# The third expert stage on 256 slots per expert, with rows exchanged by indirect transfers

## Chip, cores and metric

One core of a Trainium2 chip runs the whole program. The metric is the device time in microseconds of one execution; lower is better. Several executions are made and their median is quoted. The profile is of one further execution. Engines are called as in the profile: PE (TensorE), DVE (VectorE), ACT (ScalarE), POOL (GpSimd), SP (SyncE).

## The reference, cut to what matters

Eight phases follow one another on 4 sequences of 256 tokens of width 128 (1024 tokens): attention A0, experts F0, attention A1, experts F1, attention A2, attention A3, experts F2, attention A4, and after them a six-layer stack. The change touches F2, the second half of this block:

```python
h2 = layernorm(x, ln2_g, ln2_b)
flat = h2.reshape(-1, d)                       # N = 1024 tokens, d = 128
capacity = int(math.ceil(CAPF * N / E))        # 2.0 * 1024 / 8 = 256
gates = jax.nn.softmax(flat @ Wgate, -1)
_, top_inds = jax.lax.top_k(gates, TOPK)       # two of eight experts
mask = jnp.zeros((N, E), dtype=bool).at[jnp.arange(N)[:, None], top_inds].set(True)
pos = jnp.cumsum(mask.astype(jnp.int32), axis=0) * mask - 1
keep = (pos < capacity) & mask
...
exp_in = jnp.zeros((E, capacity, d)).at[e_flat, p_eff].set(flat[t_flat], mode='drop')
hmid = jax.nn.gelu(jnp.einsum('ecd,edf->ecf', exp_in, W1) + b1[:, None, :], approximate=False)
exp_out = jnp.einsum('ecf,efd->ecd', hmid, W2) + b2[:, None, :]
gate = gates[t_flat, e_flat] * kp
moe = jnp.zeros((N, d)).at[t_flat].add(exp_out[e_flat, p_g] * gate[:, None])
return x + moe
```

Each of the eight experts has W1 of 128x512 and W2 of 512x128. All arithmetic here is float32.

## The kernel before

The tokens lie in eight tiles of 128 tokens (NT = 8), token on the partition, width 128 in the free direction. Each engine has its own program, which runs through the phases in the same order; engines meet by semaphores (`wait_ge`, `then_inc`). The order of each engine's work is written out by hand. On DVE `issue` is an instruction without a wait and `link` one that the next waits for.

F2 goes like this. DVE normalises the rows to `hn`; PE transposes them into PSUM and ACT scales them into `hA` (128 x 1024, width on the partition). PE makes the logits (line 1468), DVE turns them into shares, finds the two chosen experts of each token (lines 1757 to 1781), makes running counts over the tiles (line 1787), and PE adds the counts within a tile by a product with a triangle of ones (lines 1481 and 1482). DVE compares with the capacity (line 1790) and keeps `wsel`, the gate of each token for each expert, zero where it was not chosen or not kept. PE transposes `wsel` (line 1485), multiplies it with the biases b2 (line 1490), and DVE copies that to the accumulator `acc` (line 1804).

Then every expert is applied to all 1024 tokens. For an expert and a half of 512 tokens, `hidden` (line 1440) makes four 128x512 products of W1 with `hA`, ACT applies Gelu to each with its bias (line 1962) into `hm`, `outputs` (line 1454) makes for each of four token tiles four products with the chunks of W2 into one PSUM bank, and DVE adds each tile of it, weighted by `wsel`, to `acc` (line 1818). PE runs `hidden` of the first expert ahead of the counting product, while DVE still looks for the chosen experts. At the end DVE adds `z` (line 1842) and puts the gated sum into `x` (line 1843), after which phase A4 normalises `x`. In the profile a float32 product shows as two PE instructions.

SP issues every DMA of the kernel: `load_expert` (lines 1167 and 1168) loads two experts ahead into the two halves of `W1` and `W2`. After the last expert of F2 it goes straight on to `last_sync`, which loads the vectors and the first layer's weights of the six-layer stack (lines 539 to 552). POOL does nothing until that stack.

Of the kernel before, what the change touches and what calls it, by code (L numbers as in the profile page):

```python
# [15 lines left out]
ALU = mybir.AluOpType  # L16
# [3 lines left out]
BF16 = mybir.dt.bfloat16  # L20
I32 = mybir.dt.int32
U8 = mybir.dt.uint8
ds = bass.ds
# [28 lines left out]
def shape_tables():  # L52
# [143 lines left out]
def packed(tables, names, rows=P):  # L196

    at, n = {}, 0
    for name in names:
# [11 lines left out]

ONE = 1
ARENA = 45056
F_NAMES = ["c_ident", "c_flip", "c_head", "c_cos8", "c_sin8", "c_rot8", "c_rotary", "c_densel",
           "c_spread", "c_first", "c_shift", "c_carry"]
B_NAMES = ["c_ident", "c_flip", "c_selmax", "c_causal", "c_causalT", "c_band", "c_bandT", "c_upto", "c_ones"]
# [31 lines left out]
def program(nc, t, out, at_f, at_b):  # L248
    ctx = ExitStack()
    with ctx:  # L250
# [21 lines left out]
        def carve(shape, dt=F32):  # L272

            n = int(np.prod(shape[1:])) * (4 if dt in (F32, I32) else 2 if dt == BF16 else 1)
# [88 lines left out]
        b2e = [carve([E, D]) for i in range(2)]  # L363
        pick = carve([E, 2, P])
        qm_i = carve([P, NT], I32)
        km_w = acc.rearrange("p t d -> p (t d)")[:, 0:B * S // 4].bitcast(I32)
# [6 lines left out]


        end = used[0]
        used[0] = bias_at
        wqk = carve([P, 2 * INNER])
# [105 lines left out]
        acc_done = sem("acc_done", "dve")  # L483
        stored = sem("stored")
        lt_psum = sem("lt_psum", "pe")
        xs_ready = sem("xs_ready", "act")
# [652 lines left out]
        def _(sp):  # L1139
# [17 lines left out]
            def load_expert(p, e, par):  # L1157
# [8 lines left out]
                else:  # L1166
                    sp.dma_start(W1[:, par, :], t[f"w1_{m}"][ds(e, 1)].rearrange("e d f -> d (e f)")).then_inc(w_loaded[par], 16)
                    sp.dma_start(W2[:, par, :, :], t[f"w2_{m}"][ds(e, 1)].rearrange("e (c p) d -> p (e c) d", p=P)).then_inc(w_loaded[par], 16)

            for p in phases:  # L1170
                if p in MOE:
                    m = MOE[p]
                    if m == 1:
                        sp.wait_ge(zeroed, ONE + 1)
                    else:
                        sp.wait_ge(x_ready, ONE + 4 * {F0: 1, F2: 4}[p])
                    for e in range(2):
# [28 lines left out]
        def _(pe):  # L1206
# [173 lines left out]
            def attention(p):  # L1380
# [38 lines left out]
                project_outputs(p, B - 1)  # L1419

            def experts(p):
                m = MOE[p]
# [48 lines left out]
                per, base = W_COUNTS[m]  # L1471
                if m != 1:

# [14 lines left out]
                if m != 1:  # L1488
# [3 lines left out]
                    last.then_inc(b2_psum, 1)  # L1492
                pe.wait_ge(acc_zero, ONE + m + 1)

                def turn(u, more):
# [34 lines left out]
        def _(dve):  # L1530
# [44 lines left out]
            def front(p, parts=(0, 1)):  # L1575

                for part in parts:
# [9 lines left out]
                    dve.sem_inc(hn_ready, 1)  # L1587

            issue(v.memset(mT[:], 0.0))
            for i in range(3):  # L1590
# [4 lines left out]
            settle()  # L1595

            for a in range(2):
                dve.wait_ge(relb_psum, ONE + a + 1)
# [145 lines left out]
            def experts(p):  # L1744
# [28 lines left out]
                for k in range(1 if p == F0 else 2):  # L1773

                    link(v.tensor_reduce(top, key, AX.X, ALU.max))
                    link(v.tensor_tensor(hit, key, wide, ALU.is_ge))
# [5 lines left out]
                if p == F2:  # L1782
# [10 lines left out]
                dve.sem_inc(w_ready, 1)  # L1793
                dve.wait_ge(wT_psum, ONE + m + 1)
                for a in range(2):
# [9 lines left out]
                settle()  # L1805
                dve.sem_inc(acc_zero, 1)  # L1806

                def add(e, half):
# [31 lines left out]
                dve.wait_ge(acc_done, ONE + 16 * m + 17)  # L1840
                if p == F2:
                    link(v.tensor_tensor(acc, acc, z, ALU.add))
                link(v.scalar_tensor_tensor(x[:], acc, tgate[:, GATE[p]:GATE[p] + 1], x[:], ALU.mult, ALU.add))
# [14 lines left out]
        def _(act):  # L1858
# [80 lines left out]
            def experts(p):  # L1939
# [3 lines left out]
                act.wait_ge(ge_in, ONE + m + 1)  # L1943
                a_(gt[:, 2], gt[:, 1], ACT.Exp).then_inc(ge_out, 1)
                with act.Fori(0, E // 2) as u:
                    for par in range(2):
# [26 lines left out]
        @block.gpsimd  # L1973
        def _(pool):
            for s in started["pool"]:
                pool.sem_inc(s, 1)
            last_pool(pool)

# [26 lines left out]
```

## Time and profile before

| what | value |
|---|---|
| time, median of 3 runs | 2537.63 us (2533.67 to 2549.89) |
| profiled execution, its own time | 2533.02 us |
| its span, first to last instruction | 2531.2 us |
| PE busy, share of the span | 88% |
| DVE, ACT, POOL busy | 53%, 38%, 15% |
| mean granted TensorE clock | 0.927 of full |

The span is 1.8 us shorter than the execution's own time. A busy share is a mean over stages with different limits, so a stage is read from its own stretch of the chain of waits and of the timeline. Clock 1.00 is 2.4 GHz and 0.50 is 1.2 GHz.

### The profile page before, as it was taken

What the parts mean: (1) busy time and instruction counts of PE and PEld (TensorE: products, weight loads), DVE (VectorE), ACT (ScalarE), POOL (GpSimd) and SP (SyncE); (2) the same over time, 40 slices, a digit from 0 to 9 for tenths busy, and PEclk for the clock granted to TensorE, in tenths of its full rate; (3) what the DMA queues carried; (4) which work ended last, traced back from release to release, by engine and by line L of the source; (5) the groups of instructions that cost most, each with busy time, mean ns of one, the idle gap of its engine ahead of it and who ended that gap; (6) DMA issues with size and microseconds to landing.
All of it is one profiled execution on the core that took longest, in us unless ns stands there. A gap on an engine that the chain in (4) does not pass through costs nothing.

```text
span 2531.2 us, 54636 instructions
## 1 busy us (share of the span) xinstructions
PE 2229.7 (88%) x21974; PEld 1350.5 (53%) x21974; DVE 1346.3 (53%) x3256; ACT 955.0 (38%) x1799; POOL 390.8 (15%) x100
## 2 busy tenths in 40 slices
PE   4978967799799688997959999999999999999996
PEld 1336734355334334672326666666666666666665
DVE  6552156333433544215546766676666667666762
ACT  0323424121122122341334545554554455455542
POOL 0000000000000000000022332333234223323330
PEclk9998959799799777897989999999999999999998
DMA  7000000000000000120000000000000000000000
GB/s 204 1 17 22 29 1 1 26 26 17 1 1 1 1 1 6 33 85 1 1 1 2 19 10 21 2 27 20 2 27 20 3 27 19 3 27 19 2 2 9
DMA packets 37744, 46.67 MB, mean 18 GB/s; under 512 B 4592, under 2 KB 32192, under 8 KB 36464
## 3 DMA queue, kind: packets, MB, share of 16 engines
q1 hardware_dynamic: 37488, 43.11, 5.7%
q8 instruction: 178, 2.92, 0.5%
q14 instruction: 78, 0.64, 0.1%
HBM read 42.52 MB, written 0.59 MB: 17 GB/s over the span
## 4 chain that ended last, share of the span: by engine, by line
PE 80%; DVE 10%; ACT 4%; issue 4%; DMA 1%; SPq 1%; DVEq 0%; POOL 0%; ACTq 0%; POOLq 0%
PE single L622 7%; PE double L1454 6%; PE double L693 5%; PE mixed L711 5%; PE single L1280 4%; PE mixed L746 3%; PE double L652 3%; PE double L1321 3%; PE double L668 3%; PE mixed L1348 3%; PE single L1276 3%; PE double L689 2%; PE single L1440 2%; PE double L1440 2%; PE double L722 2%
## 5 line engine op out<-in xcount | busy, mean ns | idle before, releaser
L1115 POOL TENSOR_TENSOR arena<-arena 128x2048 f32<-128x2048 f32 x48 | 217.8, 4537 | 1990.7 <-DVE arena L874 1990.7
L1664 DVE TENSOR_REDUCE mx<-single 128x2 f32<-128x512 f32 (+1 forms) x320 | 208.0, 664 | 179.6 <-PE single L1280 177.1
L1914 ACT ACTIVATE arena<-double 128x1024 f32<-128x1024 f32 (+1 forms) x160 | 148.5, 982 | 299.5 <-PE double L1329 299.4
L622 PE MATMUL single<-arena 128*128 128x512 f32 x384 | 213.1, 638 | 5.0 <-DVE arena L874 3.8
L1050 ACT ACTIVATE arena<-double 128x288 f32<-128x288 f32 x384 | 136.8, 408 | 188.0 <-PE double L701 187.7
L1119 POOL TENSOR_TENSOR arena<-arena 128x2048 f32<-128x2048 f32 x48 | 172.8, 3622 | 77.3 <-DVEq L885 77.3
L873 DVE TENSOR_TENSOR arena<-single,arena 128x512 f32<-128x512 f32 x192 | 132.1, 688 | 86.5 <-ACT arena L1025 79.2
L1454 PEld LDWEIGHTS double<-arena 128*128 128x128 f32 x1408 | 166.4, 197 | 14.4 <-issue 14.2
L1454 PE MATMUL double<-arena 128*128 128x128 f32 x1408 | 166.9, 281 | 3.5 <-DVEq L1806 3.5
L1025 ACT ACTIVATE arena<-single 128x512 f32<-128x512 f32 x192 | 114.9, 598 | 119.6 <-PE single L622 119.6
L1280 PE MATMUL single<-arena 32*128 32x256 bf16 (+1 forms) x640 | 142.3, 311 | 11.3 <-DVEq L1657 6.0
L693 PE MATMUL double<-arena 64*128 64x160 f32 (+1 forms) x1536 | 147.9, 310 | 2.7 <-issue 2.7
L693 PEld LDWEIGHTS double<-arena 64*128 64x128 f32 x1536 | 110.8, 186 | 48.7 <-issue 48.7
L1818 DVE SCALAR_TENSOR_TENSOR arena<-double,arena 128x128 f32<-128x128 f32 x128 | 36.0, 344 | 184.1 <-PE double L1454 184.1
L874 DVE TENSOR_TENSOR arena<-single,arena 128x512 f32<-128x512 f32 x192 | 130.7, 681 | 0.0
L711 PE MATMUL mixed<-arena 128*64 128x160 f32 (+1 forms) x1536 | 126.3, 295 | 1.6
L711 PEld LDWEIGHTS mixed<-arena 128*64 128x64 f32 x1536 | 91.7, 136 | 50.8 <-issue 22.3
L878 DVE TENSOR_REDUCE arena<-arena 128x32 f32<-128x2048 f32 x48 | 109.4, 2281 | 3.2 <-DVE arena L937 0.8
L1348 PE MATMUL mixed<-arena 128*32 128x256 f32 (+1 forms) x1280 | 86.3, 418 | 24.1 <-DVE arena L1682 23.9
L1040 ACT ACTIVATE arena<-double 128x512 f32<-128x512 f32 x192 | 99.4, 603 | 17.0 <-PE double L652 16.4
L1280 PEld LDWEIGHTS single<-arena 32*128 32x128 bf16 x640 | 39.0, 97 | 124.3 <-issue 93.1
L652 PE MATMUL double<-cf,arena 128*128 128x128 f32 x768 | 94.1, 277 | 11.4 <-POOL arena L1119 11.4
(268 smaller groups left out, 3934.5 us busy)
## 6 DMA issues: line engine op xcount, KB each, us to landing
arena<-in_w SPq DMA_DIRECT2D x32, 256.0 KB
arena<-relb_line SPq DMA_DIRECT2D x2, 3072.0 KB, 22.0
arena<-in_l_wqkv SPq DMA_DIRECT2D x6, 1024.0 KB, 5.0
arena<-in_l_wqkv SPq DMA_DIRECT2D x6, 512.0 KB, 3.6
arena<-in_l_wo SPq DMA_DIRECT2D x6, 512.0 KB, 3.9
arena<-in_w SPq DMA_DIRECT2D x16, 176.0 KB
arena<-in_l_w SPq DMA_DIRECT2D x6, 384.0 KB, 3.1
arena<-in_cb SPq DMA_DIRECT2D x1, 2000.0 KB
```

The costliest lines, as they stand in the source:

```text
L622: mm(bank[k % 2], xsT[:, j * P:j * P + P], wqk[:, 512 * c:512 * c + 512], start=True, stop=True).then_inc(pj_psum, 1)
L652: last = nc.tensor.transpose(turn_bank[k % 4][:, i * P:i * P + P], t2[:, j, LH * h:LH * h + P], ident)
L693: mm(tiles[u][:, c0:c0 + q1 - q0], KT3[rows_, i, WIN + q0:WIN + q0 + P], QT3[rows_, i, q0:q1], start=False, stop=False, skip_group_check=True)
L711: last = mm(M[i % 2][64 * u:64 * u + 64, q0:q1], V3[:, kt, LH * h:LH * h + LH], pr[:, u, c0:c0 + q1 - q0], start=kt == 0, stop=True, skip_ ...
L1050: a_(P3[:, i, u, :], score_bank[h % 3][:, 0:288], ACT.Exp, scale=8.0).then_inc(p3_ready, 1)
L1115: gp.tensor_tensor(t1[:, j, :], t1[:, j, :], t2[:, j, :], ALU.add).then_inc(pool_step, 1)
L1119: gp.tensor_tensor(t2[:, j, :].rearrange("p (h d) -> p h d", d=LH), t1[:, j, :].rearrange("p (h d) -> p h d", d=LH), rn[:, j, :, None].bro ...
L1280: last = mm(tile[:, u, :], QJb[rows_, 2 * (hp % 2) + u, qt * P:qt * P + P], kTb[rows_, keys], start=p == A1, stop=True, skip_group_check=True)
L1348: last = mm(M[j % 2][32 * k:32 * k + 32, queries], Vaug[b % 3][:, kt, 4 * k + j, :], probs[:, 2 * jp + kt, k, (j % 2) * S + queries.start: ...
L1454: last = mm(bank[4 + half][:, n * D:n * D + D], hm[:, half, c, n * P:n * P + P], w, start=c == 0, stop=c == nf - 1, skip_group_check=True)
L1664: v.tensor_reduce(mx[:, qt, 2 * hp:2 * hp + 2], bank[i % 2].rearrange("p (h k) -> p h k", h=2)[:, :, seen_keys(p, qt)], AX.X, ALU.max).the ...
L1914: a_(probs[:, s, 2 * d:2 * d + 2, :].rearrange("p k (h q) -> p (k h) q", h=2)[:, :, queries], double[d][:].rearrange("p k (h q) -> p (k h) ...
```

## The change

F2 no longer applies every expert to all tokens. Each expert has 256 slots, 2048 rows in all, in the HBM tensor `slots_in` (2048 spare rows behind them take what is not kept). DVE works out for each token and each of its two choices the row of its slot. POOL writes the rows of `hn` there by 16 indirect transfers of 128 rows of 512 bytes each (`exchange`). SP loads the slots in four DMAs, PE transposes them, ACT scales them, and each expert's products run over its own 256 slots. DVE copies the results, SP stores them to `slots_out`, and POOL fetches both results of each token by 16 more indirect transfers, which wait for all four stores. DVE adds them to `acc`, weighted.

The weights are loaded four experts ahead, from the end of A2 on. PE's `hidden` of the first expert ahead of the counting product is gone. `slots_in` is filled with zeros once, by one DMA near the start. The loads of `last_sync` wait for A4's first sequence. Two small tables come with the constants.

```diff
+    c["c_slot"] = np.broadcast_to(2 * P * np.arange(E, dtype=np.float32) - 1, (P, NT, E)).reshape(P, NT * E)
+    spare = SLOTS + np.arange(2)[None, :, None] * B * S + np.arange(NT)[None, None, :] * P + r[:, None, None]
+    c["c_spare"] = spare.reshape(P, 2 * NT)
...
         def last_sync(sp):
-            sp.wait_ge(x_ready, ONE + 12)
+            sp.wait_ge(x_ready, ONE + 17)
...
+        def exchange(pool):
+            gp = nc.gpsimd
+            pool.wait_ge(slots_zero, 16)
+            pool.wait_ge(slots_ready, ONE + 1)
+            for k in range(2):
+                for n in range(NT):
+                    gp.indirect_dma_start(t["slots_in"], bass.IndirectOffsetOnAxis(ap=to_slot[:, k, n:n + 1], axis=0),
+                                          hn[:, n, :], None).then_inc(scattered, 16)
+            pool.wait_ge(outputs_stored, 64)
+            for k in range(2):
+                for n in range(NT):
+                    gp.indirect_dma_start(back[:, k, n, :], None, t["slots_out"],
+                                          bass.IndirectOffsetOnAxis(ap=from_slot[:, k, n:n + 1], axis=0)).then_inc(gathered[2 * k + n // 4], 16)
...
+            sp.wait_ge(zero_ready, ONE + 1)
+            sp.dma_start(t["slots_in"][0:SLOTS].rearrange("(n p) d -> p n d", p=P),
+                         zero[:, None, :].broadcast_to([P, SLOTS // P, D])).then_inc(slots_zero, 16)
...
+            def slots():
+                sp.wait_ge(x_ready, ONE + 12)
+                for e in range(4):
+                    load_expert_x(e)
+                sp.wait_ge(scattered, 16 * 2 * NT)
+                for i in range(4):
+                    sp.dma_start(slots_in[:, 4 * i:4 * i + 4, :],
+                                 t["slots_in"][512 * i:512 * i + 512].rearrange("(n p) d -> p n d", p=P)).then_inc(slots_loaded[i], 16)
+                for i in range(2):
+                    for e in (2 * i + 4, 2 * i + 5):
+                        sp.wait_ge(yx_psum, ONE + e - 3)
+                        load_expert_x(e)
+                    store_outputs(i)
+                store_outputs(2)
+                store_outputs(3)
...
+                def turn_slots(e):
+                    pe.wait_ge(slots_loaded[e // 2], 16)
+                    pe.wait_ge(xex_ready, ONE + max(e - 1, 0))
+                    for j in range(2):
+                        last = nc.tensor.transpose(bank[e % 2][:, j * P:j * P + P], slots_in[:, 2 * e + j, :], ident)
+                    last.then_inc(xt_psum, 1)
...
+                    for c in range(4):
+                        mm(bank[2 + 2 * (e % 2) + c // 2][:, c % 2 * S:c % 2 * S + S], W1x[e % 4][:, c * P:c * P + P], xex[:, e % 2, :],
+                           start=True, stop=True).then_inc(hx_psum, 1)
...
+                    for j in range(2):
+                        for c in range(4):
+                            last = mm(M[e % 2][:, j * D:j * D + D], hmx[:, e % 2, c, j * P:j * P + P], W2x[e % 4][:, c, :],
+                                      start=c == 0, stop=c == 3, skip_group_check=True)
+                    last.then_inc(yx_psum, 1)
+                turn_slots(0)
+                turn_slots(1)
+                hidden(0)
+                for e in range(E):
+                    if e + 1 < E:
+                        hidden(e + 1)
+                    if e + 2 < E:
+                        turn_slots(e + 2)
+                    outputs(e)
...
-                if m != 1:
+                if p == F0:
                     pe.wait_ge(w_loaded[0], base + per)
                     for half in range(2):
                         hidden(0, half, 0)
...
+                    place = gt[:, 2]
+                    link(v.tensor_tensor(place, M[1][:, 0:NT * E].rearrange("p (t e) -> p t e", e=E),
+                                         f("c_slot").rearrange("p (t e) -> p t e", e=E), ALU.add))
...
+                    link(v.tensor_tensor(place, place, pos, ALU.mult))
+                    for what, to in ((place, chosen_at), (pos, kept), (wsel, weight)):
+                        link(v.tensor_tensor(picked, gt[:, 6:8], what[:, None, :, :].broadcast_to([P, 2, NT, E]), ALU.mult))
+                        link(v.tensor_reduce(to, picked, AX.X, ALU.add))
+                    spare = f("c_spare").rearrange("p (k t) -> p k t", k=2)
+                    issue(v.tensor_copy(from_slot, chosen_at))
+                    link(v.tensor_tensor(kept, kept, spare, ALU.mult))
+                    link(v.tensor_tensor(kept, spare, kept, ALU.subtract))
+                    link(v.tensor_tensor(kept, kept, chosen_at, ALU.add))
+                    link(v.tensor_copy(to_slot, kept))
+                    dve.sem_inc(slots_ready, 1)
...
+                    for e in range(E):
+                        dve.wait_ge(yx_psum, ONE + e + 1)
+                        v.tensor_copy(slots_out[:, 2 * e:2 * e + 2, :], M[e % 2][:, 0:2 * D].rearrange("p (n d) -> p n d", d=D)).then_inc(yx_done, 1)
+                    for i in range(4):
+                        k, half = i // 2, i % 2
+                        dve.wait_ge(gathered[i], 64)
+                        for n in range(4 * half, 4 * half + 4):
+                            issue(v.scalar_tensor_tensor(acc[:, n, :], back[:, k, n, :], weight[:, k, n:n + 1], acc[:, n, :],
+                                                         ALU.mult, ALU.add))
...
+                    for e in range(E + 1):
+                        if e < E:
+                            act.wait_ge(xt_psum, ONE + e + 1)
+                            act.wait_ge(hx_psum, ONE + 4 * max(e - 1, 0))
+                            a_(xex[:, e % 2, :], bank[e % 2][:, 0:S], ACT.Identity, scale=cols[:, 5:6], bias=cols[:, 6:7]).then_inc(xex_ready, 1)
+                        if e > 0:
...
+                                a_(hmx[:, f_ % 2, c, :], bank[2 + 2 * (f_ % 2) + c // 2][:, c % 2 * S:c % 2 * S + S], ACT.Gelu,
+                                   bias=b1e[1][:, 4 * f_ + c:4 * f_ + c + 1]).then_inc(hx_done, 1)
```

## Rows read from the trace of the kernel before

**Rows 1.** The page: busy time, share of the span and instructions of each engine.

```profile
PE 2229.7 (88%) x21974; PEld 1350.5 (53%) x21974; DVE 1346.3 (53%) x3256; ACT 955.0 (38%) x1799; POOL 390.8 (15%) x100
```

**Rows 2.** The chain of waits in order of time (start us, us, what), F2.

```profile
951.85 0.38 PE single L1244 x2
...
1035.41 10.10 PE double L1454 x64
1045.51 1.72 PE single L1440 x4
...
1052.38 7.14 PE double L1454 x64
...
1145.00 1.24 DVE arena L1842
1146.26 1.30 DVE x L1843
```

**Rows 3.** Busy time by stretch: length, PE, PEld, DVE, ACT, POOL, PEclk, DMA, GB/s.

```profile
1014.00:1024.00 10.00, 9.60 (x25) 6.26 (x26) 4.83 (x24) 3.54 (x6) 0.00 (x0) 0.50 0.11 32
...
1045.50:1143.70 98.20, 98.10 (x561) 71.11 (x559) 15.77 (x56) 40.83 (x59) 0.00 (x0) 1.00 0.22 68
...
1155.00:1187.00 32.00, 27.28 (x97) 9.67 (x96) 14.37 (x27) 6.14 (x16) 0.00 (x0) 0.54 0.00 1
...
1035.40:1040.00 4.60, 4.59 (x21) 4.60 (x22) 0.00 (x0) 0.00 (x0) 0.00 (x0) 0.50 0.00 0
```

**Rows 4.** Timeline of F2's routing and of its last additions (start us, us, what).

```profile
1002.93 0.43 DVE L1682 COPY arena<-mixed 128x256 f32<-128x256 f32 x1 [1.38 <-PE mixed L1348]
...
1018.60 0.22 DVE L1760 TENSOR_REDUCE small<-arena 128x8 f32<-128x64 f32 x1
...
1024.59 1.35 DVE L1787 TENSOR_TENSOR arena<-arena 128x8 bf16<-128x8 bf16 x7
...
1028.01 0.19 PE L1481 MATMUL mixed<-arena,cb 128*128 128x64 bf16 x1
...
1028.27 0.23 DVE L1790 TENSOR_SCALAR arena<-mixed 128x64 f32<-128x64 f32 x1 [2.33 <-PE mixed L1482]
...
1143.84 1.13 DVE L1818 SCALAR_TENSOR_TENSOR arena<-double,arena 128x128 f32<-128x128 f32 x4 [2.45 <-PE double L1454]
```

**Rows 5.** DMA issues: count, KB each, median us from issue to landing.

```profile
arena<-relb_line SPq DMA_DIRECT2D x2, 3072.0 KB, 22.0
...
arena<-in_l_w SPq DMA_DIRECT2D x6, 384.0 KB, 3.1
...
out<-x SPq DMA_DIRECT2D x1, 512.0 KB, 3.2
...
relb_line<-arena SPq DMA_DIRECT2D x1, 64.0 KB, 3.8
```

**Rows 6.** Timeline of SP's DMA queue, near the end of F2.

```profile
1101.74 0.33 SPq L1167 DMA_DIRECT2D arena<-in_w  x1
...
1102.17 0.38 SPq L1168 DMA_DIRECT2D arena<-in_w  x1
...
1116.78 0.39 SPq L539 DMA_DIRECT2D arena<-in_l_vec  x1
```

**Rows 7.** ACT's groups from 1010 to 1150 us: busy us, mean ns of one.

```profile
L1962 ACT ACTIVATE arena<-double,arena 128x512 f32<-128x512 f32 x32 | 21.7, 688 | 5.4 <-PE double L1440 5.4
...
L1962 ACT ACT_TABLE_LOAD x4 | 5.1, 1283 | 23.1 <-PE single L1440 23.1
L1876 ACT ACTIVATE arena<-double,arena 128x256 f32<-128x256 f32 x2 | 1.1, 564 | 3.5 <-PE double L1463 3.5
```

**Rows 8.** Timeline: A4's first addition to `x`, and the six-layer stack's first transpose.

```profile
1228.30 0.48 DVE L1710 SCALAR_TENSOR_TENSOR x<-arena,tgate,x 128x256 f32<-128x256 f32 x1
...
1291.87 0.69 PE L608 MATMUL mixed<-cf,arena 128*128 128x128 f32 x2 [9.65 <-DVEq L859]
```

**Rows 9.** POOL's first instructions, by line and form.

```profile
L1998 POOL MEMSET const-float32-1.0<- 128x1 f32 x1 | 0.1, 100 | 0.0
```

More of the change, by code:

```diff
@@ L21 @@
 I32 = mybir.dt.int32
+U32 = mybir.dt.uint32
 U8 = mybir.dt.uint8
@@ L272, in carve @@
         def carve(shape, dt=F32):
-            n = int(np.prod(shape[1:])) * (4 if dt in (F32, I32) else 2 if dt == BF16 else 1)
+            n = int(np.prod(shape[1:])) * (4 if dt in (F32, I32, U32) else 2 if dt == BF16 else 1)
             n = (n + 31) // 32 * 8
@@ L364, in program @@
         pick = carve([E, 2, P])
+        zero = carve([P, D])
         qm_i = carve([P, NT], I32)
@@ L372, in program @@
         rb = U[0:H, :, :].rearrange("p a b -> p (a b)").rearrange("p (a b) -> p a b", a=2)
+        slots_in = arena[:, q0:q0 + 2048].rearrange("p (n d) -> p n d", d=D)
+        slots_out = arena[:, q0 + 2048:q0 + 4096].rearrange("p (n d) -> p n d", d=D)
+        back = arena[:, q0 + 5120:q0 + 7168].rearrange("p (k n d) -> p k n d", k=2, d=D)
         end = used[0]
+        used[0] = bias_at
+        W1x = [W1[:, 0, :], W1[:, 1, :], carve([P, 512]), carve([P, 512])]
+        W2x = [W2[:, 0, :, :], W2[:, 1, :, :], carve([P, 4, D]), carve([P, 4, D])]
+        hmx = carve([P, 2, 4, 2 * P])
+        xex = carve([P, 2, 2 * P])
+        picked = carve([P, 2, NT, E])
+        chosen_at = carve([P, 2, NT])
+        kept = carve([P, 2, NT])
+        weight = carve([P, 2, NT])
+        to_slot = carve([P, 2, NT], U32)
+        from_slot = carve([P, 2, NT], U32)
+        assert used[0] <= bias_end
         used[0] = bias_at
@@ L484, in program @@
         stored = sem("stored")
+        zero_ready = sem("zero_ready", "dve")
+        slots_zero = sem("slots_zero")
+        slots_ready = sem("slots_ready", "dve")
+        scattered = sem("scattered")
+        slots_loaded = [sem(f"slots_loaded{i}") for i in range(4)]
+        wx_loaded = [sem(f"wx_loaded{i}") for i in range(4)]
+        xt_psum = sem("xt_psum", "pe")
+        xex_ready = sem("xex_ready", "act")
+        hx_psum = sem("hx_psum", "pe")
+        hx_done = sem("hx_done", "act")
+        yx_psum = sem("yx_psum", "pe")
+        yx_done = sem("yx_done", "dve")
+        outputs_stored = sem("outputs_stored")
+        gathered = [sem(f"gathered{i}") for i in range(4)]
         lt_psum = sem("lt_psum", "pe")
@@ L1419, in attention, with slots, hidden, outputs @@
                 project_outputs(p, B - 1)
+            def slots():
+                def turn_slots(e):
[4 more added lines that the diff above has]
+                    last.then_inc(xt_psum, 1)
+                def hidden(e):
+                    pe.wait_ge(wx_loaded[e % 4], 32 * (e // 4 + 1))
+                    pe.wait_ge(xex_ready, ONE + e + 1)
+                    for c in range(4):
+                        mm(bank[2 + 2 * (e % 2) + c // 2][:, c % 2 * S:c % 2 * S + S], W1x[e % 4][:, c * P:c * P + P], xex[:, e % 2, :],
+                           start=True, stop=True).then_inc(hx_psum, 1)
+                def outputs(e):
+                    pe.wait_ge(hx_done, ONE + 4 * e + 4)
+                    pe.wait_ge(yx_done, ONE + max(e - 1, 0))
+                    for j in range(2):
[12 more added lines that the diff above has]
+                    outputs(e)
             def experts(p):
@@ L1493, in experts @@
                 pe.wait_ge(acc_zero, ONE + m + 1)
+                if p == F2:
+                    slots()
+                    return
                 def turn(u, more):
@@ L1587, in front @@
                     dve.sem_inc(hn_ready, 1)
+            issue(v.memset(zero, 0.0))
             issue(v.memset(mT[:], 0.0))
@@ L1595, in _ @@
             settle()
+            dve.sem_inc(zero_ready, 1)
             for a in range(2):
@@ L1773, in experts @@
                 for k in range(1 if p == F0 else 2):
+                    if p == F2:
+                        hit = gt[:, 6 + k]
                     link(v.tensor_reduce(top, key, AX.X, ALU.max))
@@ L1806, in experts @@
                 dve.sem_inc(acc_zero, 1)
+                if p == F2:
+                    for e in range(E):
[7 more added lines that the diff above has]
+                                                         ALU.mult, ALU.add))
+                        if i % 2:
+                            settle()
+                    link(v.tensor_tensor(acc, acc, z, ALU.add))
+                    link(v.scalar_tensor_tensor(x[:], acc, tgate[:, GATE[p]:GATE[p] + 1], x[:], ALU.mult, ALU.add))
+                    return
                 def add(e, half):
@@ L1944, in experts @@
                 a_(gt[:, 2], gt[:, 1], ACT.Exp).then_inc(ge_out, 1)
+                if p == F2:
+                    for e in range(E + 1):
[4 more added lines that the diff above has]
+                        if e > 0:
+                            f_ = e - 1
+                            act.wait_ge(yx_psum, ONE + max(f_ - 1, 0))
+                            for c in range(4):
+                                act.wait_ge(hx_psum, ONE + 4 * f_ + c // 2 * 2 + 2)
+                                a_(hmx[:, f_ % 2, c, :], bank[2 + 2 * (f_ % 2) + c // 2][:, c % 2 * S:c % 2 * S + S], ACT.Gelu,
+                                   bias=b1e[1][:, 4 * f_ + c:4 * f_ + c + 1]).then_inc(hx_done, 1)
+                    return
                 with act.Fori(0, E // 2) as u:
@@ L1976, in _ @@
                 pool.sem_inc(s, 1)
+            exchange(pool)
             last_pool(pool)
@@ L1999 @@
     t = {k: nc.dram_tensor("in_" + k, v.shape, mybir.dt.from_np(v.dtype), kind="ExternalInput").ap() for k, v in d.items()}
+    t["slots_in"] = nc.dram_tensor("slots_in", (2 * SLOTS, D), F32, kind="Internal").ap()
+    t["slots_out"] = nc.dram_tensor("slots_out", (SLOTS, D), F32, kind="Internal").ap()
     t["relb_line"] = nc.dram_tensor("relb_line", (H, 2, 512), F32, kind="Internal").ap()
```

19 lines of the change are left out of this document (14 added, 5 removed).

## The prediction

> **What bounds the kernel now.** The page comes first: PE is busy for 88% of the span and POOL for 15% [rows 1], but this is a mean over phases. So the chain of waits is read next, between the end of A3 and the start of A4. There the reader sees PE alone: in F2 each expert is four steps of 1.72 us at line 1440 and 64 instructions in 7.14 us at line 1454, and DVE closes with lines 1842 and 1843 [rows 2]. One expert takes 4 x 1.72 + 7.14 = 14.02 us. The busy time by stretch agrees: from 1045.5 to 1143.7 us PE is busy for 98.10 of 98.20 us at clock 1.00, ACT for 40.83 and DVE for 15.77 [rows 3]. So F2's experts are a stretch where PE work is time. The timeline of the routing gives a second fact: DVE's running counts end at 1024.59 + 1.35 = 1025.94 us, but the counting product starts only at 1028.01, since PE still does the first expert's hidden products [rows 4].
>
> F2 ends with the write of x at 1146.26 + 1.30 = 1147.56 us [rows 2]. The sum below puts the changed end against that. All later phases start from x and have the same work, so they only move.
>
> **The change part by part.** I write c for the time one indirect transfer of 128 rows occupies POOL.
>
> Routing. Without the first expert's products the counting product can start at about 1026.05 and ends 0.25 us later, so DVE is 2.0 us early, at 1026.3. One instruction more (place) makes four of 0.26 us each up to `wsel` (0.23 us busy at line 1790 [rows 4], and 0.03 between two): 1027.3.
>
> Indices. Behind `wsel` DVE has one small product (0.26), three pairs of a product and a sum over 128 elements, and five instructions of 16 elements. A sum over 64 elements takes 0.22 us [rows 4]; one over 128 lies between this and 0.44, and I take 0.32 with its gap, nearer the low end, because 128 x 256 elements cost only 0.43 [rows 4]. The small ones I take at 0.18. That is 0.26 + 6 x 0.32 + 5 x 0.18 = 3.1 us (at the upper bound 4.2): slots are ready at 1030.4. The copies of `wT` and `acc` are queued behind this on DVE and PE's bias products wait for them, but all of it ends while the rows are scattered, so it costs nothing; without that cover it would cost the same 3.1 us.
>
> Scatter. 16c on POOL, from 1030.5. After the last issue its rows must land. Four kinds of transfer land 3.1 to 3.8 us after their issue began [rows 5], of which 0.33 is the issue itself [rows 6]: I take 2.7 behind 16c. SP waits for all 16; the four loads of the slots then land first after 3.1: PE may begin at 1036.3 + 16c. SP has nothing else that is due in that wait: the first four experts were loaded in A3.
>
> PE's part. Two instructions make a float32 product; four of 512 columns take 1.72 us, so one of 256 columns takes 0.215 and eight of them, an expert's hidden layer, 1.72. Line 1454's 64 take 7.14, so the 16 of an expert's 256 slots take 1.79. Two transposes take 0.38 [rows 2]. That is 3.89 us per expert in place of 14.02, or 31.1 for eight. ACT has one Identity of 0.564 and four Gelus that are at most 0.688 each [rows 7]: 3.3 us, under 3.89, and the Gelus of one expert run beside the outputs of the one before. The one table load of 1.28 us [rows 7] lies beside the second expert's hidden products. Weights: an expert's buffers come free three experts (11.7 us) before they are needed again. To this comes the clock. PE is idle through the scatter; in F2 before, the first 10 us of dense products ran at clock 0.50, at 1035.4 us it was 4.6 us after a short gap, and A4's start stayed near 0.54 for 32 us [rows 3]. The first has the same products, so I take 10 us at half speed, 5 us lost (between 2.3 and 15). With 0.5 for the first hand-over: 36.6 us.
>
> Store, fetch, add. DVE's last copy of 128x256 takes 0.43 [rows 4], 0.5 with its hand-over; the last of four stores lands in 3.3 (3.2 for the output's [rows 5]); then 16c and 2.7 for the fetch. At the end four additions (1.13 us [rows 4]), 1.24 for z and 1.30 for x [rows 2]: 3.7. Nothing covers this chain: PE, ACT and DVE all wait in it.
>
> Sum: 1030.5 + 16c + 2.7 + 3.1 + 36.6 + 0.5 + 3.3 + 16c + 2.7 + 3.7 = 1083.1 + 32c, against 1147.6. **The gain is 64.5 - 32c us.** It is nothing at c = 2.02 and 1% (25.3 us) at c = 1.22.
>
> The price c. No indirect transfer is in the trace, and POOL issues none. The low end: SP issues a plain DMA in 0.33 us [rows 6]. The high end: one waits for the landing of the one before, 3.1 us [rows 5]. The nearest row in kind is the skewed load from `relb_line`, 128 x 16 separate rows of 1.5 KB each, which landed 22.0 us after its issue [rows 5]: 1.37 us for 128 rows. A twin was issued beside it, so both together can be read as 0.69 us for 128 rows. Those rows' addresses are regular, while POOL must make each address from an index, so I take the slower reading, 1.37. Then 32c = 43.9 and the gain is 20.6 us.
>
> A rule that speaks against this: the Trainium skill, "DMA: Bandwidth & Descriptors", section "Anatomy of one DMA — SWDGE (gpsimd) path", gives a DMA issued by POOL a time of 2.0 us plus its bytes over 436 GB/s, and puts most of it into the wait for the write's receipt. An estimate from that page is 2.15 us for 64 KB; were each to wait for the one before, the gain would be 64.5 - 68.8, a loss of 4 us. No row of the trace shows a transfer from POOL's queue, so this stays a page's figure.
>
> The rest. The zero fill of 1 MB is issued once, behind the skewed loads near the start, when SP has nothing due before F0: nothing; without that cover it would cost about twice the 3.2 us of the output's 512 KB. The two tables add 40 KB to the first loads: 0.3 us at the 3072 KB in 22.0 us of the skewed load [rows 5]. The stack's first loads, which began at 1116.78 [rows 6], now wait for A4's first addition, at 1228.30 in the old time, 63 us before the stack's first transpose at 1291.87 [rows 8]; they still have cover. POOL's own work starts only in the stack.
>
> **The rivals.**
>
> Cheap transfers, c under 1.22. For it: SP's issue of 0.33, and 0.69 from the twin loads. At 0.69 the gain is 42.4 us, 2490.6 us. Against: POOL makes each row's address one by one.
>
> One at a time: POOL's transfers overlap little with the flight of the one before. Then c is between 3.1 - 0.33 = 2.77 (only the issue overlaps) and 3.1, and the gain turns to a loss of 24 to 35 us: 2557 to 2568. The place is `exchange`, the point from which it decides c = 2.02 (1% slower from 2.81). For it: small transfers land no sooner than 3.1 us. Against: SP's plain issues follow each other 0.43 us apart, without waiting for a landing [rows 6].
>
> Row by row: POOL spends one of its own small steps on each index. A POOL instruction of one element per partition takes 0.1 us [rows 9]; 128 of them are 12.8 us per transfer and 410 for 32: a loss of 345 us, 2878. The Trainium skill's "GPSIMD Engine Reference", section "Performance pitfalls for Q7 kernels", warns of just that, one small read per gather index that does not pipeline with the last, 102 cycles each. No row here bears it out, so it gets a small chance.
>
> Cold PE: if the clock stays at half through all eight experts, PE's part is 62 us rather than 36.6, and the gain falls to -5 at c = 1.37: 2538.
>
> That the change does not do what it says can hardly be: the products have 256 columns whatever the routing is.
>
> **How the numbers follow.** The profiled execution took 2533.0 us, 4.6 less than the median of the three runs, which spread over 16 us; the sum is made against it: 2533.0 - 20.6 = 2512.4. I predict 2512. Chances: forecast (c from 1.22 to 2.02, a gain of 0 to 25 us) 0.40; cheap 0.39; between 2.02 and 2.77, 0.04; one at a time 0.11; row by row 0.03; cold PE 0.03. About 1% is what a measurement of this kernel can tell from no change. So faster by over 1% 0.39, within 1% 0.47 (forecast, between, cold), slower 0.14. The range goes from 2490, both twin loads taken together, to 2557, the mild end of one at a time; its other end, the row-by-row case and transfers under 0.69 are left out, some 0.16.
>
> **What would show it.** In the changed profile: 32 POOL or DMA rows at the exchange, whose distance from one to the next is c; a PE gap of 6 + 16c us between the bias products and the first slot transposes; a PE stretch of about 37 us, its first 10 at clock 0.50; a second gap of about 10 + 16c us before A4; a counting product about 2 us earlier. The prediction is wrong if c is far from 1.37, if PE's stretch waits for ACT or stays cold, or if A4 or the stack loses what F2 gains.

## The result, and the profile after

The changed kernel took 2511.24 us (median of 4 executions, 2500.14 to 2520.09), the kernel before 2536.2 us beside it (4 executions). The ratio is 0.9896, with a 95% interval from 0.9864 to 0.9928: about 25 us or 1.0% less. The profiled execution took 2506.79 us with a span of 2504.8 us, 26.4 us less than the span of before.

The page after; the row answers to [rows 1].

```profile
PE 2153.4 (86%) x21542; PEld 1299.3 (52%) x21542; DVE 1339.2 (53%) x3230; ACT 925.1 (37%) x1772; POOL 421.5 (17%) x132
```

PE has 76.3 us less to do, but the span is only 26.4 us shorter: the rest became waiting. POOL has 32 instructions and 30.7 us more. The chain of waits of the changed kernel shows where, and answers to [rows 2] (start us, us, what).

```profile
1015.84 3.23 PE mixed L1589 x16
...
1026.81 0.23 PE mixed L1602
...
1031.20 0.18 DVE arena L1936
...
1038.07 18.59 issue
1056.66 0.67 PE single L1513 x2
1057.36 0.57 ACT arena L2108
1058.07 5.78 PE double L1520 x16
...
1084.52 1.73 PE double L1520 x8
1086.25 3.58 PE mixed L1528 x32
1089.86 0.44 DVE arena L1955
1090.31 2.28 DMA slots_out<-arena
1092.59 0.26 issue
1092.85 0.98 POOL arena L1172
...
1111.65 2.86 DMA arena<-slots_out,arena
1114.54 1.15 DVE arena L1960 x4
1115.71 1.24 DVE arena L1964
1116.97 1.29 DVE x L1965
```

Read it in five pieces: the routing up to the last index (line 1936); the scatter, which this chain hides in one piece of 18.59 us "issue"; PE's experts from 1056.66 to 1089.83; the store and POOL's fetch from 1089.86 to 1114.54; the additions up to the end of x at 1118.26. The end of x was 1147.56 before [rows 2]: 29.3 us less. What stands behind "issue" is in POOL's timeline (start us, us, instruction, idle time before it).

```profile
1032.31 1.15 POOL L1167 DMA_INDIRECT slots_in<-arena  x1 [1031.85 <-DVEq L1937]
1033.76 0.97 POOL L1167 DMA_INDIRECT slots_in<-arena  x1 [0.30 <-issue]
...
1051.48 0.96 POOL L1167 DMA_INDIRECT slots_in<-arena  x1 [0.30 <-issue]
```

The sixteenth transfer starts 1051.48 - 1032.31 = 19.17 us after the first: one every 1.28 us on average. The first takes 1.45 with its gap; behind it the pace is 1.26 us, of which POOL works 0.96 and lets 0.30 pass. In the fetch the distance is (1111.65 - 1092.85) / 15 = 1.25. The DMA issues (count, KB each where known, median us to landing) show that this pace is not a landing:

```profile
arena<-slots_in SPq DMA_DIRECT2D x4, 256.0 KB, 3.6
slots_out<-arena SPq DMA_DIRECT2D x4, 256.0 KB, 3.0
slots_in<-arena POOLq DMA_INDIRECT x16, 2.2
arena<-slots_out,arena POOLq DMA_INDIRECT x16, 2.8
```

A transfer lands 2.2 or 2.8 us after its issue, and the next is issued 1.25 to 1.28 us after it: two or three are under way at once. The busy time by stretch answers to [rows 3] (length, PE, PEld, DVE, ACT, POOL, PEclk, DMA, GB/s): the scatter, the first expert, the other seven.

```profile
1032.00:1053.00 21.00, 3.77 (x16) 3.48 (x16) 2.08 (x4) 0.00 (x0) 15.57 (x16) 0.50 0.15 47
1056.60:1062.00 5.40, 5.02 (x13) 3.91 (x14) 0.00 (x0) 2.81 (x5) 0.00 (x0) 0.50 0.39 105
1062.00:1089.80 27.80, 27.80 (x196) 25.87 (x194) 2.97 (x7) 14.86 (x37) 0.00 (x0) 0.99 0.37 105
```

After the scatter PE is at half clock for 5.4 us and then without a gap at full clock; ACT is busy for 14.86 of 27.80 us, and on the chain it stands only ahead of the first expert.

Behind F2 the stack's first transpose came at 1265.60, 147.3 us after x, where it was 144.3 us before (1291.87 [rows 8] less 1147.56). A4 starts at clock 0.50 for 36 us from x on, where the kernel before had 0.54 from 1155 to 1187 us [rows 3]:

```profile
1118.30:1154.30 36.00, 24.71 (x76) 8.90 (x76) 19.91 (x63) 2.89 (x8) 0.00 (x0) 0.50 0.00 0
```

So 3.0 of the 29.3 us are missing again at the end of A4; the stack took 1239.2 us, 0.1 less than before.

### The profile page after: what moved, and what is told of

Read it like the earlier page. It is cut to its first block, busy times and chain, and to the rows that moved or that the text cites. A ratio compares the mean times of both kernels' runs of the same rounds, so it can differ in the third digit from the quotient of the medians.

```text
span 2504.8 us, 53398 instructions
## 1 busy us (share of the span) xinstructions
PE 2153.4 (86%) x21542; PEld 1299.3 (52%) x21542; DVE 1339.2 (53%) x3230; ACT 925.1 (37%) x1772; POOL 421.5 (17%) x132
## 3 DMA queue, kind: packets, MB, share of 16 engines
HBM read 44.65 MB, written 3.74 MB: 19 GB/s over the span
## 4 chain that ended last, share of the span: by engine, by line
PE 77%; DVE 10%; issue 5%; ACT 4%; DMA 1%; POOL 1%; SPq 1%; DVEq 0%; ACTq 0%; POOLq 0%
PE single L661 7%; PE double L732 5%; PE mixed L750 5%; PE double L1575 4%; PE single L1365 4%; PE mixed L785 4%; PE double L691 3%; PE double L1406 3%; PE double L707 3%; PE single L1361 3%; PE mixed L1433 3%; PE double L728 2%; PE double L761 2%; PE double L1403 2%; PE double L1401 2%
## 5 line engine op out<-in xcount | busy, mean ns | idle before, releaser
L1167 POOL DMA_INDIRECT slots_in<-arena x16 | 15.6, 973 | 1036.4 <-DVEq L1937 1031.9
L1575 PEld LDWEIGHTS double<-arena 128*128 128x128 f32 x896 | 105.3, 196 | 9.2 <-issue 9.2
L1575 PE MATMUL double<-arena 128*128 128x128 f32 x896 | 105.6, 280 | 1.8 <-DVEq L1950 1.8
```

Source lines behind the costliest of these rows:

```text
L1575: last = mm(bank[4 + half][:, n * D:n * D + D], hm[:, half, c, n * P:n * P + P], w, start=c == 0, stop=c == nf - 1, skip_group_check=True)
```

## The experiments

All starts of F2 are counted from its logits product, since executions reach it between 1011.6 and 1019.9 us. From there to the end of x it is 132.7 us before (1014.88 to 1147.56) and 102.6 after (1015.63 to 1118.26). My theory after the result: the exchange costs what POOL's issue of a transfer costs, a fixed price each, and A4's 3 us have to do with the clock. Rivals: the price is that of rows or of bytes; the stack's loads, which the change moved into A4, slow A4 down.

**One choice.** The expectation says what is left out.

```diff
-            for k in range(2):          # in both loops of exchange
+            for k in range(1):
-                sp.wait_ge(scattered, 16 * 2 * NT)
+                sp.wait_ge(scattered, 16 * NT)
-                    for i in range(4):  # the additions
+                    for i in range(2):
```

> Leaves out the second choice of each token: 16 indirect transfers in place of 32, and four additions fewer groups at the end. If POOL's pace of 1.26 us per transfer is the price of the exchange, scatter and fetch each become 8 x 1.26 = 10.1 us shorter and the execution about 20 to 21 us shorter than the changed kernel's profiled 2506.8, near 2486. If the exchange is paced by the landing of rows in HBM or by fixed waits, with POOL only queueing ahead of it, each stage shrinks by less than 5 us and the time stays above 2495.

It took 2488.33 us (one execution). Its timeline has the logits and the write of x (start us, us, instruction):

```profile
1011.63 3.42 PE L1589 MATMUL mixed<-arena 128*128 128x8 f32 x16
...
1093.28 1.28 DVE L1965 SCALAR_TENSOR_TENSOR x<-arena,tgate,x 128x1024 f32<-128x1024 f32 x1
```

From the logits to the end of x it was 82.9 us, 19.7 less than 102.6; 16 transfers fewer at 1.26 are 20.2. The exchange is on the path, transfer by transfer.

**Half the rows, and half the bytes of a row.** Two kernels, each of which halves one side of a transfer. The diff shows the scatter; the fetch is changed in the same way.

```diff
-    IndirectOffsetOnAxis(ap=to_slot[:, k, n:n + 1], axis=0), hn[:, n, :], None
+    IndirectOffsetOnAxis(ap=to_slot[0:64, k, n:n + 1], axis=0), hn[0:64, n, :], None
...
-    t["slots_in"], ..., hn[:, n, :], None
+    t["slots_in"].rearrange("r (h d) -> (r h) d", h=2), ..., hn[:, n, 0:64], None
```

> Each indirect transfer moves 64 rows of 512 bytes, not 128; the second half of each tile's rows is left out. If POOL pays for each row it makes an address for, the distance between transfers falls from 1.26 us towards 0.7 (about 0.3 fixed and 0.48 busy) and the execution is some 15 us shorter. If a transfer has a fixed price, the distance stays between 1.1 and 1.26 us and the time changes by less than 5 us.

> Each indirect transfer moves 128 rows of 256 bytes, half of each row's width; the other half is left out. If the price is POOL's work on rows or on instructions, the distance between transfers stays at 1.26 us. If it is bytes moved, it falls towards 0.8 us, and the execution is over 10 us shorter.

POOL's groups of the kernel with 64 rows (busy us, mean ns of one, idle time before and what ended it):

```profile
L1167 POOL DMA_INDIRECT slots_in<-arena x16 | 14.4, 902 | 1040.1 <-DVEq L1937 1035.5 <-issue 4.6
L1172 POOL DMA_INDIRECT arena<-slots_out,arena x16 | 14.4, 898 | 44.8 <-DMA slots_out<-arena 40.2 <-issue 4.6
```

and of the kernel with rows of 256 bytes:

```profile
L1167 POOL DMA_INDIRECT slots_in<-arena x16 | 15.5, 970 | 1034.3 <-DVEq L1937 1029.7 <-issue 4.6
L1172 POOL DMA_INDIRECT arena<-slots_out,arena x16 | 15.3, 954 | 45.0 <-DMA slots_out<-arena 40.4 <-issue 4.6
```

With 128 rows of 512 bytes the two groups show 973 and 948 ns. Half the rows take off 0.05 to 0.07 us, half the bytes nothing, and the 4.6 us of gaps in each exchange stay. From the logits to x it is 100.1 us (64 rows) and 102.45 (256 bytes). So nearly all of the price belongs to the transfer, neither to rows nor to bytes. The times, 2505.94 and 2508.3, are of one execution each and lie within the spread of the changed kernel (2500.14 to 2520.09), so it is the traces that decide. Whether a transfer of more than 128 rows costs the same was not tried.

**The first expert's hidden products put back.** PE again makes eight products ahead of the counting product, whose results nothing uses.

```diff
                 if p == F2:
+                    pe.wait_ge(wx_loaded[0], 32)
+                    for half in range(2):
+                        for c in range(4):
+                            mm(bank[c], W1x[0][:, c * P:c * P + P], hA[:, half * 512:half * 512 + 512], start=True, stop=True)
                     pe.wait_ge(cnt_ready, ...)
```

> Puts the first expert's hidden products back ahead of the counting product, over all 1024 tokens, with their results unused. By the prediction's step on the routing the counting product then waits for PE again, the first scatter starts about 2 us later than in the changed kernel (1032.3 us there) and F2 ends about 2 us later (1118.3 there). If the removal of these products was worth nothing, the scatter starts within 0.5 us of before.

PE's timeline (start us, us, instruction): the logits, the last of the eight products, the counting product.

```profile
1012.38 3.42 PE L1589 MATMUL mixed<-arena 128*128 128x8 f32 x16
...
1023.75 1.88 PE L1602 MATMUL double<-arena 128*128 128x512 f32 x4
1025.47 0.19 PE L1605 MATMUL mixed<-arena,cb 128*128 128x64 bf16 x1
```

The counting product stands 13.09 us behind the logits, with the change 11.18 (1015.63 to 1026.81): 1.9 us, and the first scatter is 1.83 later. At the end of x 1.1 us of it are left, since PE's part is 32.5 instead of 33.2 us. It took 2520.88 us (one execution), but its stack alone was 13 us longer than in the profile of the changed kernel (1252.4 against 1239.2), so that total says nothing of this edit.

**PE kept at work in its pauses, and the stack's loads earlier.** The first of three kernels gives PE unused products in both pauses of the exchange (for this the scatter counts on four semaphores instead of one), the second lets the stack's loads begin with A4 rather than behind its first sequence, the third does both.

```diff
-        scattered = sem("scattered")
+        scattered = [sem(f"scattered{i}") for i in range(4)]
...
+                def keep_warm(count):
+                    for i in range(count):
+                        mm(bank[2], ident, hA[:, 0:512], start=True, stop=True)
+                keep_warm(3)
+                for i, count in enumerate((3, 3, 1)):
+                    pe.wait_ge(scattered[i + 1], 64)
+                    keep_warm(count)
...
+                keep_warm(8)            # behind the last expert's outputs
+                for i, count in enumerate((5, 5, 5, 8)):
+                    pe.wait_ge(gathered[i], 64)
+                    keep_warm(count)
```

```diff
-            sp.wait_ge(x_ready, ONE + 17)
+            sp.wait_ge(hn_ready, ONE + 2 * A4 + 1)
```

> PE runs unused 128x512 products in both of its pauses, between the bias products and the first slot transposes and between the last outputs and A4. If PE's clock state is what the pauses cost, the slot products run at clock 1.00 from the start (33.2 us becomes about 31) and A4's first 36 us, at 0.50 in the changed kernel, run at 1.00 at least at first and become 8 to 14 us shorter; the execution is 8 to 16 us shorter than the changed kernel, near 2496. If A4's own thin products set its clock, A4 falls back at once, and only the 2 us of the slots are won.

> The stack's first loads wait for A4's first normalised rows, not for its first addition, so they fall into A4's first 20 us. If the burst of loads is what made the clock dip to 0.72 at 78 to 90 us of A4 and A4 3 us longer than before (147.3 against 144.3 us), A4 returns to about 144.3 and the dip is gone or moves with the loads. If the dips come from A4's own pauses, they stay where they are, and the time does not change beyond its spread.

> Both of these together. If both causes hold, the execution is 11 to 19 us shorter than the changed kernel, near 2495; if only the pauses count, as with the unused products alone.

They took 2511.39 us (ratio 0.9885, interval 0.9837 to 0.9933), 2510.9 (0.9899, 0.9869 to 0.9928) and 2507.88 (0.9895, 0.9852 to 0.9937): no difference from the change itself that these runs can tell, and none reached the 2495 or 2496 us of the expectations. Busy time by stretch of the first of them (columns as in [rows 3]): the first expert, A4's first 6 us, the 30 us after these.

```profile
1061.00:1066.40 5.40, 4.87 (x16) 3.93 (x17) 0.00 (x0) 3.87 (x7) 0.00 (x0) 0.70 0.38 103
...
1121.95:1127.95 6.00, 3.42 (x8) 1.16 (x7) 5.38 (x33) 0.00 (x0) 0.00 (x0) 1.00 0.00 0
1127.95:1157.95 30.00, 24.69 (x76) 8.90 (x76) 14.52 (x30) 2.88 (x8) 0.00 (x0) 0.50 0.00 1
```

Ahead of the experts the unused products raise the first stretch from clock 0.50 to 0.70 and PE's part falls from 33.2 to 32.6 us. Ahead of A4 they hold 1.00 for its first 6 us, and then it is 0.50 for the next 30 although PE is busy for 24.69 of them: A4's own work at its start fell back to half clock here, with the clock at 1.00 ahead of it. From the logits to x it is 102.05 us, so 0.6 us are won in F2 and not 2. A4 took 151.8 us, 4.5 longer, and with both edits 151.9, because the clock fell again later in A4 (the rows are with the next experiment). With the early loads alone A4 took 147.3 us, as in the changed kernel. Whether the loads make it fall is read from stretches of 12 us: the kernel with early loads alone, whose loads were issued from 1128.18 to 1134.12 us,

```profile
1172.00:1184.00 12.00, 11.86 (x75) 3.66 (x74) 6.28 (x14) 2.25 (x3) 0.00 (x0) 0.72 0.00 0
```

the kernel with both edits, whose loads were long over too,

```profile
1192.54:1204.54 12.00, 11.71 (x59) 3.26 (x63) 6.81 (x11) 3.15 (x4) 0.00 (x0) 0.72 0.00 0
```

the changed kernel, while the stack's loads run,

```profile
1196.26:1208.26 12.00, 11.85 (x75) 3.65 (x74) 6.66 (x15) 2.38 (x3) 0.00 (x0) 0.72 0.53 201
```

and the kernel with 64 rows, again while they run.

```profile
1197.40:1209.40 12.00, 11.32 (x94) 4.92 (x94) 7.76 (x18) 3.22 (x6) 0.00 (x0) 1.00 0.61 206
```

The 0.72 is a mean of the two levels; in the changed kernel the part at half clock is

```profile
1198.80:1205.60 6.80, 6.80 (x29) 1.69 (x27) 2.58 (x5) 0.29 (x1) 0.00 (x0) 0.50 0.54 202
```

The clock falls with the DMA engines at 0.00, and it stays at 1.00 with them at 0.61 and 206 GB/s. So the loads are neither needed for a fall nor enough for one, and that rival of mine falls.

**Both kernels once more.** No edit; the question is whether A4's fall of the clock belongs to the program or to the execution.

> The changed kernel itself once more, for its A4 (147.3 us from x to the stack's first transpose in its first profile, with the clock at 0.72 in 12 us of it). If the fall of the clock is fixed by the program, A4 takes 147.3 us again with the fall 78 to 90 us after x; if it varies from execution to execution, A4 takes some other value between 144 and 152 us and the falls lie elsewhere, or are missing. F2, from the logits to x, should take 102.6 us again by both.

> The kernel before once more, for its A4 (144.3 us in its first profile, without a fall of the clock). If the 3 us that A4 took longer after the change belong to the change, A4 takes 144.3 us again at clock 1.00; if they are the spread of executions, it may take up to 152 us here too. F2, from the logits to x, should take 132.7 us again by both.

The changed kernel took 2503.38 us: F2 102.6 us again, but A4 145.8 instead of 147.3. Its busy time by stretch, the place of the first profile's fall and a place 30 us later:

```profile
1193.00:1205.00 12.00, 11.32 (x94) 4.92 (x94) 7.77 (x18) 3.22 (x6) 0.00 (x0) 1.00 0.53 198
1223.00:1229.00 6.00, 6.00 (x41) 1.88 (x43) 2.80 (x5) 1.16 (x2) 0.00 (x0) 0.73 0.01 3
```

The fall has moved, so the program does not fix it. The kernel before took 2530.43 us with F2 at 132.6 and A4 at 144.3 us, without a fall, as in its first profile. What the falls cost shows in the clock over 90 us of A4, from 40 to 130 us behind x: the kernel before, the changed kernel, the kernel with both edits.

```profile
1187.56:1277.56 90.00, 84.73 (x722) 33.36 (x725) 46.53 (x96) 35.58 (x48) 0.00 (x0) 1.00 0.00 1
...
1158.26:1248.26 90.00, 84.93 (x685) 32.49 (x683) 46.61 (x96) 34.53 (x47) 0.00 (x0) 0.96 0.11 40
...
1154.54:1244.54 90.00, 86.45 (x664) 32.28 (x663) 45.74 (x94) 31.94 (x45) 0.00 (x0) 0.91 0.00 1
```

A4 took 144.3, 147.3 and 151.9 us in these. The other profiles with A4's work unchanged lie between on the same line: 1.00 and 144.3 us (64 rows, and the kernel before once more), 0.98 and 145.8 (the changed kernel once more), 0.96 and 147.3 (early loads), 0.94 and 148.8 (256 bytes), 0.92 and 150.3 (hidden products), 0.91 and 151.1 (one choice), 0.91 and 151.8 (unused products). So A4's length goes with its falls, and the 3 us of the first profile are such a fall. What causes a fall isn't shown. Whether the new F2 makes one likelier stays open too: there was none in two profiles before, and at least one in eight of nine after.

**The fetch by sequence.** If the fetch is 16 issues long, A4 need not wait for all of them: its first sequence needs the tiles 0 and 1 only. POOL fetches both choices of a tile one after the other; DVE adds and normalises the tiles 0 and 1, then 2 and 3, and the tiles 4 to 7 in small pieces between A4's first maxima. Nothing of the work is left out.

```diff
-            for k in range(2):
-                for n in range(NT):
+            for n in range(NT):
+                for k in range(2):
...
-                  .then_inc(gathered[2 * k + n // 4], 16)
+                  .then_inc(gathered[n // 2], 16)
...
-                pe.wait_ge(hn_ready, ONE + 2 * p + 1 + (b == B - 1))
+                pe.wait_ge(hn_ready, ONE + 2 * p + 1 + (min(b, 2) if p == A4 else b == B - 1))
...
+            def by_sequence(b):
+                tiles = slice(TB * b, TB * b + TB if b < 2 else NT)
+                for i in range(b, b + 1 if b < 2 else B):
+                    dve.wait_ge(gathered[i], 64)
+                yield from add_experts(tiles)
+                yield from normalise_steps(hn[:, tiles, :], x[:, tiles, :], 1e-5)
+                dve.sem_inc(hn_ready, 1)
...
+                for i in range(16):
+                    maxima(p, 0, range(i, i + 1))
+                    if i >= 2:
+                        for _ in range(3):
+                            next(late, None)
```

> The fetch goes through the tokens sequence by sequence (both choices of tiles 0 and 1 first) and DVE adds, writes x and normalises per sequence: the first two sequences as they land, the tiles 4 to 7 in small pieces between A4's first row maxima. If POOL's 1.25 us per transfer is what A4's start waits for, A4's first transpose comes 12 x 1.25 = 15 us sooner, and about 5 us more since DVE's additions and normalisation before it are for a quarter of the tokens; DVE's late pieces (about 8 us, beside 0.4 us free per maximum) then give 2 to 6 us back. By the sum 14 to 18 us sooner than the changed kernel: 2493 to 2498 us. The rival says that A4's first maxima, which DVE and PE make in turn, cannot bear the late pieces, so that A4's second sequence starts no sooner than before: 2507 to 2513 us.

It took 2496.19 us (median of 6, 2486.08 to 2509.27), ratio 0.9852, interval 0.9824 to 0.9881, against 0.9896 (0.9864 to 0.9928) for the change: the intervals overlap, and the traces decide. Its timeline (start us, us, instruction):

```profile
1012.01 3.42 PE L1589 MATMUL mixed<-arena 128*128 128x8 f32 x16
...
1101.93 0.69 PE L1329 MATMUL single<-cf,arena 128*128 128x128 f32 x2 [15.84 <-DVEq L1890]
...
1246.70 0.69 PE L647 MATMUL mixed<-cf,arena 128*128 128x128 f32 x2 [9.56 <-DVEq L898]
```

and the changed kernel's:

```profile
1125.51 0.69 PE L1329 MATMUL single<-cf,arena 128*128 128x128 f32 x2 [35.69 <-DVEq L1711]
...
1149.92 0.66 PE L1329 MATMUL single<-cf,arena 128*128 128x128 f32 x2 [0.88 <-DVE mx L1790]
...
1265.60 0.69 PE L647 MATMUL mixed<-cf,arena 128*128 128x128 f32 x2 [9.65 <-DVEq L898]
```

From the logits, A4's first transpose comes after 89.9 us instead of 109.9, as expected. DVE's late pieces lengthen A4's first sequence from 24.4 us to 30.7, so 13.7 us are left there, and 15.3 at the stack. Its second transpose stands in its chain of waits:

```profile
1132.64 0.68 PE single L1329 x2
```

Two things were changed together here, the order of the transfers and DVE's work per sequence. By the expectation they are worth 15 and 5 us of the 20 at A4's first transpose; no run has one without the other. Its median is the lowest of the complete kernels here.

## Why the prediction was right

2512 was predicted and 2511.24 measured. The mechanism held: PE's work was time, the exchange cost a price per transfer, and nothing covered it. But the agreement of the total is closer than that of its terms, and that part is luck. Against the profiled execution of before I put the gain at 20.6 us; F2 gave 30.1 from its logits (29.3 at the end of x), and A4 took back 3. Step by step:

- Routing: the counting product stands 11.18 us behind the logits, predicted 11.2; the last index is there after 15.7, predicted 15.5. The experiment with the products put back shows 1.9 of these 2.0 us at the counting product. Too small in the sum: POOL's first transfer starts 0.9 us behind the last index (1031.37 to 1032.31), where I had 0.1.
- The price c: 1.26 against 1.37, inside the forecast's case (1.22 to 2.02) by a hair. That the skewed load came so near is luck: its 1.37 us was a time divided among rows, and here half the rows change the price by only 0.05 to 0.07. With the landing, the scatter took 21.4 us against 24.6. The loads of the slots, 2.9 against 3.1.
- PE's part: 33.2 against 36.6. An expert at full clock takes 0.22 + 1.79 + 1.73 = 3.74 us against 3.89 as I had it; the Gelus are 477 ns each and hidden. The larger part is the clock, which was at 0.50 for 5.4 us and not for 10. I had misread the 10 us: the first 4.2 us of that stretch [rows 3] are two transposes and the thin logits product, and the hidden products behind them were at 0.50 for 5.6 us only, as two stretches of the kernel before show:

```profile
1018.20:1023.80 5.60, 5.60 (x8) 2.46 (x9) 4.38 (x21) 2.81 (x4) 0.00 (x0) 0.50 0.00 0
1023.80:1028.00 4.20, 4.20 (x10) 1.62 (x9) 1.77 (x11) 3.19 (x5) 0.00 (x0) 0.97 0.01 4
```

- Store: 3.0 against 3.8 with the copy. Fetch 21.7 against 24.6. Additions 3.72 against 3.7.

These differences are 3.2 + 0.2 + 3.4 + 0.8 + 2.9 = 10.5 us, less about 1.1 for POOL's start and the indices: the 9.4 by which F2 was better than the sum, counted from the logits. At the end of x it is 8.7. That the total met 2512 nevertheless has three causes that the sum did not contain: A4 took 3.0 back, the gain between the medians (25.0) is 1.3 smaller than the 26.3 that are left, and the sum started from an execution 3.2 us below the median of the four runs (2536.2). That leaves 8.7 - 3.0 - 1.3 - 3.2 = 1.2 us, from 2512.4 down to 2511.24.

Two of the signs were off too. PE's first pause was 20.0 us (1036.69 to 1056.66) and not 6 + 16c, 26 at c = 1.26, since the bias products ran during the scatter. The second was 35.7 and not 10 + 16c, 30, since A4's normalisation lies in it. And [rows 5] show three kinds of transfer that land in 3.1 to 3.8 us, not four; no term changes by that.

The rivals. One at a time fell, since transfers overlap. The Trainium skill, "DMA: Bandwidth & Descriptors", section "Anatomy of one DMA — SWDGE (gpsimd) path", has 2.0 us plus the bytes over 436 GB/s for a transfer, 2.15 us for these as an estimate. The landing of 2.2 us in the scatter agrees with that, and that of 2.8 in the fetch is more. The pace of 1.26 us shows that a landing isn't the price of one in a row of them. Row by row fell too: 64 indices more cost 0.05 to 0.07 us. The Trainium skill's "GPSIMD Engine Reference", section "Performance pitfalls for Q7 kernels", warns of a small read for each index; the trace shows no such price here. Cold PE fell with 0.99 from 1062 us on. Cheap transfers began at 1.22, so the true c lay 0.04 above the border between the two likeliest cases. The time stands at that border as well: a ratio of 0.9896 is just beyond the 1% within which the forecast's case was booked, and its interval covers both sides. So c tells the two cases apart, and the time does not.

For A4 and the stack I said only that they move. The stack did, to 0.1 us in the first profile. A4 did not: its clock fell once, which goes with all of the 3.0 us. Such falls come at places that change with the execution; what causes them, and whether the new F2 makes them more frequent, isn't settled.

## What to carry to other kernels

An exchange of rows through HBM by indirect transfers costs a nearly fixed price per transfer on the issuing engine (1.26 us for 128 rows, 1.20 for 64), so count transfers, not rows or bytes, and set that count against the PE work saved. Such a chain can't be made cheaper by smaller pieces, but its consumers can be let in early: ordering the transfers by who needs them first, with the additions split in the same way, gave 15 us in the traces, where keeping PE warm and moving loads gave nothing. When one phase of a long kernel seems to lose what another won, profile the same kernels again, and set the phase's length against its granted clock, before an explanation is built on it.

## What the runs showed of the hardware

- An indirect transfer from POOL takes 0.96 us of its time and 0.30 us to the next, with 128 rows of 512 or 256 bytes; with 64 rows 0.90 and 0.30. The first of the scatter takes 1.15, the first of the fetch 0.98.
- It lands 2.2 (write) to 2.8 us (read) after its issue, with two or three under way at that pace (128 rows of 512 bytes).
- A4's first 36 us run at clock 0.50 before and after the change; unused products ahead of them give 6 us of 1.00 and then the same 0.50.
- A4's later part shows falls of the granted clock to 0.50 (0.72 as the mean of 12 us, PE busy for 11.71 to 11.86 of them), also with the DMA engines idle, and in one program at different places in different executions. Over eleven profiles A4's length goes with them: 144.3 us at a granted clock of 1.00 from 40 to 130 us behind x, 147.3 at 0.96, 151.9 at 0.91.
